# Attention scores of batches 1 to 7 as one bf16 contraction of depth 72 instead of an f32 contraction of depth 8

### What does this kernel compute?

```python
def attn_b(x, W_attn, b_attn, W_proj, b_proj):      # x: layer-normed, 8 x 256 x 128
    H, hd = 16, 8
    q, k, v = jnp.split(x @ W_attn + b_attn, 3, axis=2)
    q, k, v = (a.reshape(B, T, H, hd).transpose(0, 2, 1, 3) for a in (q, k, v))
    q, k = rope(q), rope(k)                         # angles by head, not by position
    att = jnp.einsum('bhqd,bhkd->bhqk', q, k) * (1.0 / math.sqrt(hd))
    att = softmax(where(causal, att, -inf))
    y = einsum('bhqk,bhkd->bhqd', att, v).transpose(0, 2, 1, 3).reshape(B, T, C)
    return y @ W_proj + b_proj
x = x + attn_b(layernorm(x), W_attn, b_attn, W_proj, b_proj)
```

### What does the change do?

Queries and keys of batches 1 to 7 are split exactly into three bf16 parts each. GpSimd does this in four operations of 128 x 512; SyncE stores the parts to DRAM in six transfers and loads them back in eighteen, so that for each head all nine pairs of parts lie over 72 partitions. One bf16 matmul then replaces each f32 one. Batch 0 keeps the f32 form. Queries and keys are projected one batch earlier than before: X and QK of batch 1 move ahead of the first step, and ScalarE takes them out of PSUM before its first exponentials. All copies of C go to ScalarE; before, VectorE had every second one. Some buffers move within SBUF.

```diff
@@ -191,11 +191,18 @@
         bv = sb("bv", [P, C])
         bpj = sb("bpj", [P, C])
         wpj = sb("wpj", [P, C])
-        qm = arena[:, 0:2048].rearrange("p (s i t) -> p s i t", s=2, i=GH)
-        kT = arena[:, 2048:2560].rearrange("p (s t) -> p s t", s=2)
-        qraw = arena[:, 2560:2816]
-        PR = arena[:, 3072:6144].rearrange("p (w j k) -> p w j k", w=2, j=GH)
+        KR = 9 * HD
+        q9 = arena[:, 0:4096].bitcast(BF16).rearrange("p (s h t) -> p s h t", s=2, h=NH)
+        k9 = arena[:, 4096:8192].bitcast(BF16).rearrange("p (s h t) -> p s h t", s=2, h=NH)
         PT = arena[:, 8192:11264].rearrange("p (w n) -> p w n", w=2)
+        PR = arena[:, 11264:14336].rearrange("p (w j k) -> p w j k", w=2, j=GH)
+        qm = SQ[:, 0:1024].rearrange("p (i t) -> p i t", i=GH)
+        kT = SQ[:, 1024:1280]
+        qkf = SQ[:, 1280:1792]
+        decay_f = decay[:].rearrange("p r b t -> p (r b t)")
+        qk_rest = decay_f[:, 0:512]
+        qk_part = decay_f[:, 512:1280].bitcast(BF16).rearrange("p (s n) -> p s n", s=3)
+        qk_dram = [nc.dram_tensor(f"qk_parts{k}", [3, 2, HD, NH, S], BF16).ap() for k in range(2)]
         va = U[:].rearrange("p n c -> p (n c)")
         va = va.rearrange("p (s q h d) -> p s q h d", s=2, q=QT, h=NH)
         ngm = sb("ngm", [P, 2, 2, QT, 2])
@@ -332,7 +339,7 @@
 
 
 
-        AS = {q: sem(f"a_{q}") for q in ("r0", "r", "t", "ta", "tv", "qm", "s", "m", "e", "o", "oe", "ot", "rd", "y",
+        AS = {q: sem(f"a_{q}") for q in ("r0", "r", "t", "ta", "tv", "sp1", "sp2", "sp3", "sp4", "ps0", "ps1", "pl0", "pl1", "s", "m", "e", "o", "oe", "ot", "rd", "y",
                                          "xb")}
 
         def each_block(engine, step):
@@ -732,18 +739,18 @@
 
         def own_extras(t):
             b, g = t // NG, t % NG
-            first = [("X", b + 1)] if g == 0 else [("QK", b + 1)] if g == 1 else [("V", b + 1)] if g == 2 else []
+            first = [("X", b + 2)] if g == 0 else [("QK", b + 2)] if g == 1 else [("V", b + 1)] if g == 2 else []
             last = [("Y", b - 1)] if g == 1 else [("P", b - 1)] if g == 2 else []
             return [u for u in first if u[1] < B] + [u for u in last if 0 <= u[1] < B]
 
-        T_SEQ = [("X", 0), ("QK", 0), ("V", 0)]
+        T_SEQ = [("X", 0), ("QK", 0), ("X", 1), ("QK", 1), ("V", 0)]
         for t_ in range(NT4):
             T_SEQ += [("A0", t_), ("A1", t_), ("C", t_)] + own_extras(t_)
         T_SEQ += [("Y", B - 1), ("P", B - 1)]
         T_AT = {u: n for n, u in enumerate(T_SEQ)}
 
         def t_on_vector(u):
-            return u[0] in ("A0", "A1", "V", "P") or u == ("QK", 0) or (u[0] == "C" and u[1] % 2 == 1)
+            return u[0] in ("A0", "A1", "V", "P") or u == ("QK", 0)
 
         T_OUT, n_out = {}, {True: 0, False: 0}
         for u_ in T_SEQ:
@@ -809,10 +816,11 @@
             def qk_out(b):
                 t_made(a, ("QK", b))
                 if b >= 2:
-                    a.wait_ge(f["qm"], GH * (b - 1))
-                nc.scalar.activation(qraw, t_bank(("QK", b))[:, 0:S], ACT.Identity, bias=bqk[:, 0:1])
-                nc.scalar.activation(kT[:, b % 2, :], t_bank(("QK", b))[:, S:2 * S], ACT.Identity,
-                                     bias=bqk[:, 1:2]).then_inc(f["ta"], 1)
+                    a.wait_ge(f["sp2"], b - 1)
+                for w in range(2):
+                    last = nc.scalar.activation(qkf[:, w * S:(w + 1) * S], t_bank(("QK", b))[:, w * S:(w + 1) * S],
+                                                ACT.Identity, bias=bqk[:, w:w + 1])
+                last.then_inc(f["ta"], 1)
 
             def y_out(b):
                 t_made(a, ("Y", b))
@@ -820,6 +828,8 @@
 
             outs = {"X": x_out, "QK": qk_out, "Y": y_out, "C": c_out}
             x_out(0)
+            x_out(1)
+            qk_out(1)
             exps(0, 0)
             exps(0, 1)
             for t in range(NT4 + 1):
@@ -845,9 +855,9 @@
 
                 t_made(v, ("QK", 0))
                 for i in range(GH):
-                    nc.vector.tensor_scalar(qm[:, 0, i, :], t_bank(("QK", 0))[:, 0:S], bqk[:, 0:1], own[:, i:i + 1],
+                    nc.vector.tensor_scalar(qm[:, i, :], t_bank(("QK", 0))[:, 0:S], bqk[:, 0:1], own[:, i:i + 1],
                                             ALU.add, ALU.mult)
-                nc.vector.tensor_scalar(kT[:, 0, :], t_bank(("QK", 0))[:, S:2 * S], bqk[:, 1:2], None, ALU.add)\
+                nc.vector.tensor_scalar(kT, t_bank(("QK", 0))[:, S:2 * S], bqk[:, 1:2], None, ALU.add)\
                     .then_inc(f["tv"], 1)
 
             def maxima(t, h):
@@ -862,11 +872,6 @@
                 if h == 0 and t >= 2:
                     v.wait_ge(f["o"], t - 1)
                 nc.vector.tensor_copy(PT[:, t % 2, 512 * h:512 * (h + 1)], t_bank((f"A{h}", t))[:]).then_inc(f["tv"], 1)
-
-            def c_out(t):
-                t_made(v, ("C", t))
-                nc.vector.tensor_copy(probsT(t, 1), t_bank(("C", t))[:].rearrange("p (j q) -> p j q", q=P))\
-                    .then_inc(f["tv"], 1)
 
             def v_out(b):
                 t_made(v, ("V", b))
@@ -892,7 +897,7 @@
                 nc.vector.tensor_tensor(heads, o[:, :, :, 0:HD], bcast(rden[:, t % 2, :, :], HD),
                                         ALU.mult).then_inc(f["y"], 1)
 
-            outs = {"V": v_out, "P": p_out, "C": c_out}
+            outs = {"V": v_out, "P": p_out}
             first_qk()
             maxima(0, 0)
             maxima(0, 1)
@@ -929,22 +934,49 @@
                 nc.gpsimd.tensor_tensor(xb, xb, bpj[:].unsqueeze(1).broadcast_to([P, QT, C]), ALU.add)\
                     .then_inc(f["xb"], 1)
 
-            def split_q(b):
+            def split(b):
+
                 p.wait_ge(*T_OUT[("QK", b)])
                 if b >= 2:
-                    p.wait_ge(f["s"], 2 * NG * (b - 1))
-                for i in range(GH):
-                    nc.gpsimd.tensor_scalar(qm[:, b % 2, i, :], qraw, own[:, i:i + 1], None, ALU.mult)\
-                        .then_inc(f["qm"], 1)
+                    p.wait_ge(f[f"ps{(b - 1) % 2}"], 16 * 6 * ((b - 1 + 1) // 2))
+                nc.gpsimd.tensor_copy(qk_part[:, 0, :], qkf).then_inc(f["sp1"], 1)
+                p.wait_ge(f["sp1"], b)
+                nc.gpsimd.tensor_tensor(qk_rest, qkf, qk_part[:, 0, :], ALU.subtract).then_inc(f["sp2"], 1)
+                p.wait_ge(f["sp2"], b)
+                nc.gpsimd.tensor_copy(qk_part[:, 1, :], qk_rest).then_inc(f["sp3"], 1)
+                p.wait_ge(f["sp3"], b)
+                nc.gpsimd.tensor_tensor(qk_part[:, 2, :], qk_rest, qk_part[:, 1, :], ALU.subtract).then_inc(f["sp4"], 1)
 
             p.wait_ge(LN["lnb"]["r"], 1)
             rows(1)
+            rows(2)
             residual(0)
-            for b in range(1, B):
+            split(1)
+            for b in range(2, B):
                 if b + 1 < B:
                     rows(b + 1)
-                residual(b)
-                split_q(b)
+                residual(b - 1)
+                split(b)
+            residual(B - 1)
+
+        def attention_sync(sp):
+            f = AS
+            for b in range(1, B):
+                w = b % 2
+                rounds = (b + 1) // 2
+                sp.wait_ge(f["sp4"], b)
+                for k in range(3):
+                    for e in range(2):
+                        sp.dma_start(qk_dram[w][k, e].rearrange("d h t -> h d t"),
+                                     qk_part[:, k, e * S:(e + 1) * S]).then_inc(f[f"ps{w}"], 16)
+                sp.wait_ge(f[f"ps{w}"], 16 * 6 * rounds)
+                if b >= 2:
+                    sp.wait_ge(f["s"], 2 * NG * (b - 1))
+                for i in range(3):
+                    for k in range(3):
+                        r = slice((3 * i + k) * HD, (3 * i + k + 1) * HD)
+                        sp.dma_start(q9[r, w, :, :], qk_dram[w][i, 0]).then_inc(f[f"pl{w}"], 16)
+                        sp.dma_start(k9[r, w, :, :], qk_dram[w][k, 1]).then_inc(f[f"pl{w}"], 16)
 
         def attention_tensor(pe):
             f = AS
@@ -995,18 +1027,26 @@
                 b, g = t // NG, t % NG
                 u = 2 * t + h
                 if g == 0 and h == 0:
-                    t_taken(pe, ("QK", b))
-                if b and h == 0:
-                    pe.wait_ge(f["qm"], GH * (b - 1) + g + 1)
+                    if b == 0:
+                        t_taken(pe, ("QK", 0))
+                    else:
+                        pe.wait_ge(f[f"pl{b % 2}"], 16 * 18 * ((b + 1) // 2))
                 if u >= 2:
                     pe.wait_ge(f["e"], u - 1)
                 heads = (2 * h, 2 * h + 1)
                 for qt in range(QT):
+                    at, kw = P * qt, P * (qt + 1)
                     for j in heads:
-                        r = slice(32 * j, 32 * j + 32)
-                        nc.tensor.matmul(score_bank(t, j)[:, P * qt:P * qt + P * (qt + 1)],
```

(15 more changed lines are left out.)

### What does the profiler show before the change?

The page is one execution under the profiler, slowest core; times in us unless marked ns, Lnnn a source line. Parts: engine busy times, 40 slices in busy tenths (PEclk is TensorE's granted clock), DMA queues, the critical chain, the costliest instruction groups (busy, mean ns, idle before and its releaser), DMA issues.

```text
span 930.5 us, 15003 instructions
## 1 busy us (share of the span) xinstructions
PE 732.7 (79%) x4525; PEld 516.5 (56%) x4537; DVE 597.6 (64%) x1304; ACT 496.3 (53%) x1306; POOL 420.4 (45%) x384
## 2 busy tenths in 40 slices
PE   1786898989989599867784499999997798766770
PEld 1434544435444257757774276766665477666670
DVE  7686598998989675433344657777776684433433
ACT  5565696887969432344344346666665342443440
POOL 5409487786868201676663122222110003766751
PEclk9786699999999787997787569999999698989985
DMA  7500000000000100111123000000000101111114
GB/s 188 162 0 1 1 1 1 0 1 1 0 1 1 45 1 10 32 43 36 39 39 97 1 1 2 1 2 1 2 2 1 46 1 23 39 37 40 37 29 136
DMA packets 33797, 25.64 MB, mean 28 GB/s; under 512 B 6080, under 2 KB 30216, under 8 KB 33738
## 3 DMA queue, kind: packets, MB, share of 16 engines
q1 hardware_dynamic: 28362, 15.19, 5.8%
q0 software_dynamic: 5376, 9.72, 4.4%
HBM read 17.55 MB, written 8.39 MB: 28 GB/s over the span
## 4 chain that ended last, share of the span: by engine, by line
PE 63%; DVE 14%; issue 9%; another core or an unknown queue 4%; ACT 3%; DMA 2%; POOL 2%; DVEq 2%; SPq 0%; ACTq 0%; POOLq 0%
PE banks L1626 11%; PE banks L706 7%; PE banks L1007 6%; PE banks L696 6%; PE banks L657 3%; PE banks L1617 3%; PE banks L1040 3%; PE banks L1021 3%; DVE conv L1455 3%; PE banks L649 3%; PE banks L1012 2%; PE banks L677 2%; DVE X L605 1%; DVEq L543 1%
## 5 line engine op out<-in xcount | busy, mean ns | idle before, releaser
L1207 POOL TENSOR_TENSOR conv<-conv,bcr 128x512 f32<-128x512 f32 x128 | 160.4, 1273 | 53.8 <-DVE conv L1455 51.0
L403 POOL DMA_INDIRECT arena<-rows_x,trow x80 | 83.8, 1047 | 172.6 <-DVE trow L553 149.7
L1455 DVE TENSOR_TENSOR_SCAN conv<-decay,banks 128x512 f32<-128x512 f32 x128 | 149.1, 1202 | 12.1 <-PE banks L1626 7.1
L1626 PE MATMUL banks<-conv,ident 128*128 128x512 f32 x256 | 140.8, 633 | 12.3 <-DVE xnT L1462 11.0
L378 ACT ACTIVATE conv<-banks,arena 128x128 f32<-128x128 f32 x320 | 91.4, 371 | 102.3 <-PE banks L696 71.5
L706 PE MATMUL banks<-arena,conv 128*128 128x128 f32 x640 | 96.6, 299 | 37.2 <-ACT conv L378 19.4
L788 ACT ACTIVATE arena<-banks,ngm 128x128 f32<-128x128 f32 (+1 forms) x256 | 86.6, 421 | 73.4 <-DVE ngm L857 73.4
L412 POOL DMA_INDIRECT results<-bcr,drow x80 | 95.5, 1194 | 59.0 <-DVE bcr L565 24.5
L696 PE MATMUL banks<-arena 128*128 128x128 f32 x640 | 96.2, 298 | 24.2 <-DVE arena L545 17.9
L706 PEld LDWEIGHTS banks<-arena,conv 128*128 128x128 f32 x640 | 86.8, 210 | 42.3 <-issue 27.7
L696 PEld LDWEIGHTS banks<-arena 128*128 128x128 f32 x640 | 85.4, 208 | 32.5 <-DVE arena L545 16.7
(11 more groups left out here) (235 smaller groups left out, 1311.2 us busy)
## 6 DMA issues: line engine op xcount, KB each, us to landing
arena<-results SPq DMA_DIRECT2D x16, 256.0 KB, 4.8
we<-in_L_ffn_We SPq DMA_DIRECT2D x1, 2048.0 KB
we<-in_L_ffn_We SPq DMA_DIRECT2D x8, 256.0 KB
rows_x<-D SPq DMA_DIRECT2D x8, 256.0 KB, 2.8
arena<-rows_x,trow POOLq DMA_INDIRECT x80
results<-bcr,drow POOLq DMA_INDIRECT x80
X<-in_L_attn_a_x SPq DMA_DIRECT2D x4, 256.0 KB, 3.7
out<-X SPq DMA_DIRECT2D x4, 256.0 KB, 2.3
```

What stands on the lines that cost most here:

```text
L403: nc.gpsimd.indirect_dma_start(xrow[:, j % UB, :], None, rows_x[k], bass.IndirectOffsetOnAxis(ap=trow[:, j % UB:j % UB + 1], axis=0))\
L1207: nc.gpsimd.tensor_tensor(hst[:, u, :], hst[:, u, :], Csb[:, i % 2, :], ALU.mult).then_inc(m3_hc, 1)
L1455: nc.vector.tensor_tensor_scan(hst[:, u, :], decay[:, u, :, :].rearrange("p b t -> p (b t)"), src[:], 0.0, ALU.mult, ALU.add).then_inc(m3_ ...
L1626: nc.tensor.matmul(bank[4 + h][:], ident[:], hst[:, u, :], start=(m == 0 and u < 2), stop=(m == NP - 1 and u >= 2)).then_inc(m3_ns, 1)
```

### What were the times without the change?

| | before |
|---|---|
| median of 3 runs | 930.4 us (928.18 to 933.66) |
| profiled execution, its time / its span | 932.31 us / 930.5 us |
| TensorE matmuls busy, whole span | 732.7 us (79%) |
| VectorE / ScalarE / GpSimd busy, whole span | 597.6 / 496.3 / 420.4 us |
| 585 to 605 us (attention): TensorE / VectorE / ScalarE / GpSimd busy of 20 us | 19.23 / 14.01 / 12.82 / 4.89 us |
| granted TensorE clock, 525 to 545 us / 565 to 705 us, as a share of 2.4 GHz | 0.50 / 1.00 |
| chain that ended last | TensorE 63%, VectorE 14%, issue 9% |

### What was predicted before the run?

It took TensorE as bound nearly back to back, with a second loop through ScalarE's copy of C as long as the step. A 14 us gain over 28 steps, less some 3 us at the start, gave 919 us, range 907 to 931.

### Did it help?

Change in run time: +2.3%.

The changed kernel is slower: 951.8 us (median of 10 runs, 947.93 to 953.38) beside 932.03 us for the kernel before on the same chip; the ratio is 1.0233, 95% interval 1.0198 to 1.0267. The forecast was 919 us.

A forecast was written before the change was run, and what follows sets the result against it.

The forecast's parts named there:

- the DMA term: Attention loads: eighteen 64 KB loads, 4.5 times the bytes of a transfer landing in 4.8 us, have about four steps, 19 us.
- if they overlap: Condition on a batch's eighteen loads: overlapping one another, they should manage within about four steps, 19 us.
- The strongest way to the other side: Loads on 8 partitions land singly, 2.4 us each; a batch waits 43 us instead of 20, about 1,080 us; slower: 0.10.
- The compute side: Attention: bf16 scores save about 0.4 us per half; counted 0.5 us for each of 28 steps, 14 us.
- steps without projections: Attention steps governed by the loop through ScalarE's copy of C, about 4.78 us; steps with projections stay TensorE-bound.
- The start: Attention's start gives back some 3 us: ScalarE takes out batch 1's X and QK before its first exponentials, at half clock.
- both terms: Attention: the gain of 14 us over 28 steps and the some 3 us given back at the start.

### Why was the prediction wrong?

**The main cause: the loads of the next batch land too late.** In the changed kernel a batch's eighteen loads of 8 rows x 8 KB ran at 66 GB/s and took 18 to 21 us. TensorE waited for them in four of seven batches, 24.0 us together, up to 7.4 us at a time, and worked at half clock right behind each wait. With the same nine pairs of parts fetched by six loads of 24 rows the loads ran at 156 GB/s, no wait was left, and the kernel took 0.9884 (0.9826 to 0.9941) of the time before, where the changed kernel takes 1.0233. The attention stretch was 204.3 us before, 220.4 us in the changed kernel and 187.0 us with the 24-row loads: of the 33.4 us between the last two, 24.0 are the waits. Most of the other 9.4 us lies behind them: from its first scores to those of the next batch, batches 1, 3 and 5, which had waited, took 21.7 to 22.0 us, 19.6 us with the 24-row loads. The granted clock stood at 0.50, which is 1.2 GHz, for 4 to 6 us behind each wait.

**The step that failed was the size of the DMA term, on both sides.** The forecast took a 256 KB transfer that lands in 4.8 us, counted 4.5 times its bytes, set this against 19 us, "which should do if they overlap", and so put the loads into its sum at nothing. They cost 24.0 us of waits and some 8 us at half clock behind them.

The load side. The transfer that it started from was not of the shape of the new ones, whose 64 KB lie in only 8 rows. What orders the rates is how many rows one load has (GB/s in the windows read, and the time from the first issue to the end of a batch's loads):

| loads of a batch | rows in a load | DMA share while they run | GB/s | a batch's loads, us |
|---|---|---|---|---|
| 18 of 64 KB (the changed kernel) | 8 | about 0.5 | 66 | 18 to 21 |
| 10, mostly of 128 KB | 16 | up to full | 139 at first, then falling | 11 |
| 20, mostly of 64 KB (rows of 4 KB) | 16 | up to full | 131 to 141, then falling | 10 to 11 |
| 6 of 192 KB, source in plain order | 24 | 0.69 to 0.76 | 152 to 156 | 8 |
| 6 of 192 KB, source read by its 8 dimensions first, then by 3 parts | 24 | 0.47 to 0.50 | 131 to 164 | 9 |

Neither the number of engines (the first and the last line both show a share of one half) nor the number of loads (the second and third) orders the rates; rows in a load do. Eight rows at 66 GB/s are 8.2 GB/s for each row. Consecutive loads of 8 rows did not add up their rates: that is where "if they overlap" failed. Why they did not, and whether reading or writing a row is what is slow, no run here shows. In all five layouts a load's rows are also the SBUF partitions that it writes, so a limit at the partitions would order the rates in the same way; no run tells the two apart.

The Trainium skill, "DMA: Bandwidth & Descriptors", section "Rules for kernel authors", says that an outermost dimension below 16 confines a transfer to at most that many of the 16 engines. The traces agree as to the share: about 0.50 with 8 rows, and again about 0.50 with 24 rows whose source has 8 outermost. As to the rate the measurement decides: those 24 rows moved up to 164 GB/s at that share, the 8 rows 66. The same section of the Trainium skill advises to join small transfers, as under 64 KB one pays mostly overhead. At 64 KB no such overhead showed here: 20 loads, sixteen of 64 KB and four of 32 KB, took 10 to 11 us, about as long as 10 of twice the size.

The other side, the room. The forecast gave the loads four steps, 19 us. In the trace with the 24-row loads the chain ahead of them reads, by engine (start us, length us):

```profile
577.98 0.87 ACT L821 ACTIVATE SQ<-banks,bqk 128x256 f32<-128x256 f32 x2
```

```profile
578.91 0.61 POOL L942 CAST decay<-SQ 128x512 bf16<-128x512 f32 x1 [14.51 <-ACT SQ L821]
...
581.51 1.16 POOL L948 TENSOR_TENSOR decay<-decay 128x512 bf16<-128x512 f32 x1
```

```profile
582.70 5.95 SPq L969 DMA_DIRECT2D qk_parts<-decay  x8
590.11 0.29 SPq L976 DMA_DIRECT2D arena<-qk_parts  x1
```

```profile
602.49 0.49 PE L1045 MATMUL banks<-arena 72*128 72x128 bf16 x4
```

Queries and keys leave PSUM at 577.98, the split ends at 582.7, the stores are issued and landed by 590.1, and only then can the loads start; the scores that need them come at 602.49. The room is 12.4 us, not 19. In the changed kernel, with six stores instead of eight, the loads of the four batches that waited were issued 12.1 to 15.5 us before TensorE stood ready for them:

```profile
595.26 0.27 SPq L978 DMA_DIRECT2D arena<-qk_parts  x1
```

TensorE stood ready for this batch at 609.50, 6.51 us ahead of the scores at 616.01, so its room was 14.2 us. A load set of 8 to 11 us fits into such a room, one of 18 to 21 us does not. The loads of the three batches in between were issued 20 to 21 us ahead of their use, and TensorE did not wait for them.

**The strongest way to the other side named a mechanism that fits, at the wrong price.** It named loads on 8 partitions that come in one after another, at 2.4 us each and 1,080 us in all, with a chance of 0.10 for slower. A steady 66 GB/s fits loads that come in one after another, but at 18 us for 18 about 1.0 us each, so the time was 952 us. That the trace shows no landing of a single load leaves the order of landing as a reading of the rate.

**The compute side held in its mechanism; two of its sizes missed, both on the slow side.** The forecast said that a half's scores would take 0.40 to 0.50 us instead of 0.85; the chain of waits in the changed kernel has 0.44 and 0.33 us. It said that the loop through mask, maxima, exponentials, ScalarE's copy of C and the product with the values would set steps without projections, at 4.78 us. The timeline of the kernel with 24-row loads shows that loop: the products with the values (L1078) come 4.66 us apart, TensorE is idle ahead of each, and the second one starts 0.2 us after ScalarE's copy of C (L809) has ended.

```profile
569.01 0.86 PE L1078 MATMUL banks<-arena,U 128*32 128x256 f32 x16 [1.06 <-issue]
...
569.80 0.50 PE L1045 MATMUL banks<-arena 72*128 72x128 bf16 x4
...
570.14 0.38 PE L1050 MATMUL banks<-cmask,identb 128*128 128x256 bf16 x2
...
570.90 0.68 DVE L867 TENSOR_REDUCE ngm<-banks 128x2 f32<-128x512 f32 x1
...
571.62 1.35 ACT L795 ACTIVATE arena<-banks,ngm 128x128 f32<-128x128 f32 x4 [1.07 <-DVE ngm L867]
...
572.85 0.61 ACT L809 ACTIVATE arena<-banks 128x512 f32<-128x512 f32 x1
...
573.67 0.86 PE L1078 MATMUL banks<-arena,U 128*32 128x256 f32 x16 [0.71 <-issue]
```

The X transpositions of two batches in a row, first in the kernel before, then with the 24-row loads:

```profile
609.52 0.38 PE L959 MATMUL banks<-ident,stage 128*128 128x128 f32 x2
...
631.81 0.38 PE L959 MATMUL banks<-ident,stage 128*128 128x128 f32 x2
```

```profile
571.24 0.38 PE L989 MATMUL banks<-ident,stage 128*128 128x128 f32 x2
...
590.85 0.38 PE L989 MATMUL banks<-ident,stage 128*128 128x128 f32 x2
```

A batch took 22.3 us before and 19.6 us here. From the first scores of batch 1 to the block behind the attention it was 171.4 us before (555.70 to 727.06) and 153.0 us here (562.59 to 715.56): 18.4 us gained where 14 were forecast. The start gave back less than the 3 us forecast: from the very first scores to the first scores of batch 1 it took 27.4 us before (528.35 to 555.70) and 28.5 us here (534.11 to 562.59), 1.1 us more. That is 17 us net in the attention stretch, where 11 were forecast. The timed runs show only some 11 us of it, 1.2% of 921.22 us. The stretches come from one execution each, and the time outside the attention varied from 717 to 726 us among six profiled executions, so the difference stays open; that 0.9884 lies so near the ratio forecast for the whole change, 0.988, is in part luck, since both terms were off. How much of the gain the bf16 scores bring and how much the move of C to ScalarE, no run shows apart.

### What carries over to other kernels?

A prefetch (data loaded ahead of its use) is sized by two numbers from traces: the rate of a transfer with as many rows as the new one has, not the landing time of a wide one; and the room between the last step that its data need and their first use, not the length of the iteration. Many loads of few rows can often be laid out as fewer loads of many: here joining 8-row loads to 24 rows turned 2.3% slower into 1.2% faster with the same loaded bytes. A wait of TensorE cost more than its length here: behind waits of 3.2 to 7.4 us the matmuls ran at half clock, and the batch took some 2 us more.

### What did the runs show of the hardware?

In loads of 8 rows of 8 KB a row streamed at about 8.2 GB/s, and loads queued behind one another did not add to that: 8 rows a load gave 66 GB/s, 16 rows 131 to 141 at first, 24 rows up to 164. With 24 rows a load, eight engines with three rows each (read from a share of about 0.50) took about 9 us a batch, twelve with two (a share of 0.75) 8 us. An estimate from rate and share: an engine moved some 8 GB/s with one row of a load, 13 with two and 16 to 20 with three; whether the engines or the partitions that they write set these figures stays open. Halving the length of 16 rows and doubling the number of loads changed little (11 us a batch, then 10 to 11).
